# Causal attention weights loaded once per group of four heads, and the group loop written out

**Profile.** How to read it: one execution, slowest core, us unless ns; L and a number is a source line. 1 busy time by engine, 2 the same in 40 slices (tenths; PEclk the granted TensorE clock), 3 DMA queues, 4 the chain that set the end, 5 groups by cost and what they waited for, 6 DMA issues and landing times. The chain is left out here.

```text
span 2577.8 us, 47808 instructions
## 1 busy us (share of the span) xinstructions
PE 2216.7 (86%) x16033; PEld 1821.8 (71%) x16033; DVE 1779.1 (69%) x3023; ACT 1660.0 (64%) x4087; POOL 1013.5 (39%) x702
## 2 busy tenths in 40 slices
PE   5799898899889989988989984789888878988877
PEld 2588897788788878877978871567665456766634
DVE  4666676576666667665766765777876568787755
ACT  2566676576666667665766761687886348888832
POOL 3434444343344435334434433344443124444420
PEclk9899999999999999998999996898999889899989
DMA  4101101011111111111111012110110001111100
GB/s 159 29 21 26 31 21 32 21 30 23 26 31 22 32 21 26 27 26 32 21 22 31 21 32 89 24 27 20 28 24 21 0 13 26 23 24 24 24 9 33
DMA packets 113822, 75.38 MB, mean 29 GB/s; under 512 B 72579, under 2 KB 96557, under 8 KB 113077
## 3 DMA queue, kind: packets, MB, share of 16 engines
q1 hardware_dynamic: 113652, 73.24, 11.9%
HBM read 48.32 MB, written 6.55 MB: 21 GB/s over the span
## 5 line engine op out<-in xcount | busy, mean ns | idle before, releaser
L785 DVE TENSOR_TENSOR plA<-turned,phA 128x512 fp32r<-128x512 f32 (+3 forms) x512 | 285.5, 583 | 254.5 <-ACT phA L695 253.0
L843 POOL TENSOR_TENSOR qh<-qf,zero 128x512 fp32r<-128x512 f32 x130 | 135.1, 1039 | 792.5 <-DVE qf L745 772.2
L681 ACT ACTIVATE p32A<-scA,nm 128x896 f32<-128x896 f32 (+3 forms) x257 | 245.8, 956 | 257.9 <-DVE nm L772 255.2
L772 DVE TENSOR_REDUCE nm<-scA 128x1 f32<-128x896 f32 (+3 forms) x257 | 261.2, 1017 | 167.5 <-PE scA L525 147.6
L695 ACT ACTIVATE phA<-turned 128x512 fp32r<-128x512 f32 (+3 forms) x512 | 251.5, 517 | 87.1 <-PE turned L537 87.0
L1334 POOL TENSOR_TENSOR pb_l<-pb_l,rs_l 128x512 f32<-128x512 f32 x128 | 157.3, 1229 | 375.3 <-DVE rs_l L1282 375.3
L537 PE MATMUL turned<-ident,p32A 128*128 128x128 f32 x1664 | 244.8, 276 | 0.0
L1164 ACT ACTIVATE pb_l<-s_ps_l,nm_l,r_l 128x128 f32<-128x128 f32 x512 | 226.9, 459 | 0.0
L549 PE MATMUL po<-phA,vhl 128*128 128x256 f32 (+1 forms) x902 | 220.2, 282 | 0.0
L550 PE MATMUL po<-plA,vhl 128*128 128x256 f32 (+1 forms) x902 | 212.8, 282 | 0.0
L496 PE MATMUL scA<-kh,qh 128*128 128x512 f32 (+3 forms) x514 | 199.1, 387 | 11.7 <-ACT p32A L681 11.7
(11 more groups left out here) (216 smaller groups left out, 6522.7 us busy)
## 6 DMA issues: line engine op xcount, KB each, us to landing
vs_l<-v_l SPq DMA_DIRECT2D x140, 128.0 KB, 2.2
rb<-denominators SPq DMA_DIRECT2D x64, 256.0 KB, 4.2
wts<-split_weights SPq DMA_DIRECT2D x34, 384.0 KB, 4.7
wv<-split_weights SPq DMA_DIRECT2D x34, 128.0 KB, 4.0
split_weights<-whl SPq DMA_DIRECT2D x2, 2048.0 KB, 7.0
wo<-in_wo_dram SPq DMA_DIRECT2D x33, 64.0 KB, 3.8
X<-in_xT_dram SPq DMA_DIRECT2D x1, 2048.0 KB
tab_of<-in_rot_dram SPq DMA_DIRECT2D x2, 1024.0 KB
```

The lines of the kernel that those rows point to most:

```text
L681: act.activation(p32[s][u % 2][:, 0:w], sc[s][:, 0:w], ACT.Exp, bias=nm[:, s, u % 2:u % 2 + 1], accum_out=den[:, e, t:t + 1]).then_inc(exp ...
L772: dve.tensor_reduce(nm[:, s, u % 2:u % 2 + 1], sc[s][:, 0:w], AX.X, ALU.max, negate=True).then_inc(mx_ready[s], 1)
L785: dve.tensor_tensor(half_block(pl, t, j0, j1), src, half_block(ph, t, j0, j1).bitcast(F32), ALU.subtract).then_inc(pl_ready, 1)
```

**Old kernel.**

| what | value |
|---|---|
| median of three runs | 2577.47 us (2576.36 to 2590.7) |
| profiled execution: time, span | 2579.61 us, 2577.8 us |
| mean granted TensorE clock | 0.931 |
| attention loop, by the windows view 110 to 1538 us: PE, DVE, ACT, POOL busy | 1299.99, 979.38, 944.68, 593.94 us of 1428 us |
| PEclk, DMA share in that window | 0.95, 0.13 |
| whole span: PE, PEld, DVE, ACT, POOL | 86%, 71%, 69%, 64%, 39% |

**Reference program.**

```python
h = _layernorm(x, axis=-1) * (1 + ca) + sa
...
q, k, v = jnp.einsum('bsx,xAnh->Abnsh', input, w)
q = q + q_bias[:, None, :]
a = jnp.einsum('bnqh,bnkh->bnqk', q, k) * h ** (-0.5)
...
pos_scores = jnp.einsum('bnqh,nvh->bnqv', q, emb) * h ** (-0.5)
a = a + relative_causal(pos_scores)
mask = jnp.tril(jnp.ones((s, s), dtype=bool))
a = jax.nn.softmax(jnp.where(mask, a, NEG_INF), axis=-1)
o = jnp.einsum('bnqk,bnkh->bqnh', a, v).reshape(b, s, n * h)
out = o @ (out_kernel * (fan_in * fan_out) ** (-0.25)) + out_bias
```

**Change tried.** The weights `wts`, `wv` and `wo` are loaded once per group and not once per iteration. `wo` comes in the first iteration of the group (passes 0 and 1), the others for the next group in the last two: `wv` after pass 3 of iteration `r = 2`, `wts[0]` after pass 0 of `r = 3`, and `wts[1]` after pass 2 of `r = 3`. TensorE waits for them only where new ones come in. The group loop is a Python loop on all five engines, so that its four turns are written out and counts are constants.

```diff
--- before.py
+++ after.py
@@ -467,26 +467,27 @@
             load_w(1, 0)
             load_wv(0)
             load_wo(1, 0)
-            with sp.Fori(0, PAIRS // 2) as group:
+            for group in range(PAIRS // 2):
+                now, new = group, (group + 1) % (PAIRS // 2)
+
                 for r in range(B):
                     it = B * group + r
-                    now = sp.snap(group + 0)
-                    u = now if r < B - 1 else sp.snap(group + 1) & 3
-
                     for h in range(SLOT):
                         reciprocals(SLOT * it + h, h % 2)
-                        if h == 0:
+                        if (r, h) == (0, 0):
                             load_wo(0, now)
-                            load_w(0, u)
-                            load_wv(u)
-                        elif h == 1:
+                        elif (r, h) == (0, 1):
                             load_wo(1, now)
-                        elif h == 2:
-                            load_w(1, u)
+                        elif (r, h) == (2, 3):
+                            load_wv(new)
+                        elif (r, h) == (3, 0):
+                            load_w(0, new)
+                        elif (r, h) == (3, 2):
+                            load_w(1, new)
             for p in range(2):
-                sp.wait_ge(w_in[p], 16 * (ITERS + 1))
-                sp.wait_ge(wo_in[p], 16 * (ITERS + p))
-            sp.wait_ge(wv_in, 32 * (ITERS + 1))
+                sp.wait_ge(w_in[p], 16 * (PAIRS // 2 + 1))
+                sp.wait_ge(wo_in[p], 16 * (PAIRS // 2 + p))
+            sp.wait_ge(wv_in, 32 * (PAIRS // 2 + 1))
             sp.wait_ge(rb_in, 16 * (HEADS + 1))
 
         @block.tensor
@@ -571,7 +572,7 @@
             for s in range(2):
                 scores(0, s, 0, 0)
             pe.wait_ge(vl_ready, 4)
-            with pe.Fori(0, PAIRS // 2) as group:
+            for group in range(PAIRS // 2):
                 for r in range(B):
                     it = B * group + r
                     for h in range(SLOT):
@@ -589,12 +590,12 @@
                                 pe.wait_ge(qf_ready, 2 * n + 3)
                             elif u == 2:
                                 pe.wait_ge(qf_ready, 2 * n + 4)
-                                if h == 0:
-                                    pe.wait_ge(w_in[1], 16 * it + 16)
-                                elif h == 1:
-                                    pe.wait_ge(wv_in, 32 * it + 64)
-                                elif h == 2:
-                                    pe.wait_ge(w_in[0], 16 * it + 32)
+                                if (r, h) == (0, 0):
+                                    pe.wait_ge(w_in[1], 16 * group + 16)
+                                elif (r, h) == (B - 1, 1):
+                                    pe.wait_ge(wv_in, 32 * group + 64)
+                                elif (r, h) == (B - 1, 2):
+                                    pe.wait_ge(w_in[0], 16 * group + 32)
                             elif e == 0:
                                 pe.wait_ge(kl_ready, 4 * g + 6)
                             else:
@@ -643,7 +644,10 @@
                                 turn(n, u, 0)
                                 if has_product(h, u):
                                     if e == 0:
-                                        pe.wait_ge(wo_in[1 - h // 2], 16 * it + 16)
+                                        if r == 0:
+                                            pe.wait_ge(wo_in[1 - h // 2], 16 * group + 16)
+                                        elif (r, h) == (1, 0):
+                                            pe.wait_ge(wo_in[1], 16 * group + 32)
                                         pe.wait_ge(ot_ready, n + 3)
                                     pe.wait_ge(out_taken, 2 * n + 3 - e)
                                     product(po, e, 1 - h // 2)
@@ -652,7 +656,6 @@
             pe.wait_ge(pl_ready, NPARTS * HEADS + NPARTS)
             pe.wait_ge(out_taken, 2 * HEADS + 1)
             outputs((2, 4), SLOT - 1, 1)
-            pe.wait_ge(wo_in[1], 16 * ITERS + 16)
             pe.wait_ge(ot_ready, HEADS + 3)
             pe.wait_ge(out_taken, 2 * HEADS + 2)
             product(po, 0, 1)
@@ -707,7 +710,7 @@
                     take(first_bank[k % 4], k, what, c, 0, 0)
             for s in range(2):
                 exp(0, 0, s, 0)
-            with act.Fori(0, PAIRS // 2) as group:
+            for group in range(PAIRS // 2):
                 for r in range(B):
                     it = B * group + r
                     for h in range(SLOT):
@@ -801,10 +804,10 @@
                     take_v(first_bank[k % 4], c, 0, 0)
             for s in range(2):
                 maximum(0, 0, s)
-            with dve.Fori(0, PAIRS // 2) as group:
+            for group in range(PAIRS // 2):
                 for r in range(B):
                     it = B * group + r
-                    now, later = group, group if r < B - 1 else (group + 1) & 3
+                    now, later = group, group if r < B - 1 else (group + 1) % (PAIRS // 2)
                     for h in range(SLOT):
                         n, g, e = SLOT * it + h, 2 * it + h // 2, h % 2
 
@@ -862,7 +865,7 @@
             pool.sem_inc(ot_ready, 2)
             split_q(0, 1, 0)
             split_q(1, 0, 0)
-            with pool.Fori(0, PAIRS // 2) as group:
+            for group in range(PAIRS // 2):
                 for r in range(B):
                     it = B * group + r
                     for h in range(SLOT):
```

**Predicted.** The prediction took TensorE to bound the attention loop. It summed 110.5 us of wv waits, 24 us of lower clock and 16 us of loop edges to 150 us saved, 2427 us; with 5 us back, 2432 us, range 2405 to 2462.

**After the run.** The edit saved 6.8% of the run time.

The changed kernel takes 2405.83 us (median of four runs, 2401.95 to 2407.9). Its ratio to the kernel before, which took 2576.36 to 2590.7 us in four runs (median 2579.39), is 0.9318 by the means of the runs, with a 95% interval of 0.9287 to 0.9349: 6.8% faster. The profiled execution has a span of 2403.8 us against 2577.8 us, 174.0 us less.

What follows compares the result with a forecast made beforehand.

Steps and rivals of the forecast that it cites:

- the cause: Attention loop: TensorE stops once per iteration for wv, loaded late behind the reciprocals' store; 16 waits, 110.5 us.
- two of its terms: Attention loop: lower clock around the wv stops, 24 us, and the hardware loop's edges, about 16 us, both expected saved.
- a third taken off for nothing: Attention loop: 5 us expected back as short waits between scores, maxima and exponentials.
- TensorE is the bound, and the 16 waits of 110.5 us go whole: Attention loop: TensorE, busy 75.03 of 76 us, sets the pace; all 110.5 us waiting for wv disappear.
- It is the place of the load that does it: SyncE's queue: wv is issued only after pass 0's reciprocals, whose store holds the queue 10.5 us; TensorE idles 7.78 us.
- More than a pass ahead: Load of wv: the change issues it more than a pass before its use, four times instead of sixteen.
- The lower clock behind each stop costs 1.5 us, 24 us in all: TensorE around each wv stop: clock falls to 0.77 over 15 us; 1.5 us estimated per stop, 24 us total.
- the bounds 0 and 3.45 us: Limits for clock loss per wv stop: 3.45 us of full clock missing, part while TensorE was idle anyway.
- The three turns of the hardware loop cost 16 us: Hardware loop edges: 5.8 us of TensorE issue time and most of 11.7 us waiting for ScalarE; about 16 us go.
- the wait for ScalarE comes from another engine's turn: Hardware loop edges: most of TensorE's 11.7 us wait for ScalarE is taken to be the other engines' own turns.
- Some 5 us come back, because the stops let the other engines catch up: Attention loop: without stops for VectorE, ScalarE and GpSimd to catch up, short waits may show, 5 us.
- The rival: Written-out loop: code fetch pauses engines in all 64 passes, adding some 320 us, about 2750 us; slower by over 1%: 0.02.

**Why the prediction missed: the cause was right, two of its terms too small and a third taken off for nothing.**

The main cause of the gain is that TensorE no longer stops for wv, the weights of the projection of v. The kernel before issued this load behind the store of the reciprocals of pass 0, which holds SyncE's queue for 10.5 us, and needed it in the middle of pass 1; at the stop read closest TensorE had been waiting for 1.0 us when the queue moved on, and three more loads and the transfer itself came after that. TensorE, which sets the pace of the attention loop, stood idle 16 times, 110.5 us in all, and lost 38.4 us more around the same stops, most of it in matmuls at the lower clock. That is 149 of the 174 us by which the profiled span shrank. With the loads of the change alone, in the old hardware loop, the kernel took 0.9426 of the time before, 148 us less.

The prediction gave 2432 us with a range of 2405 to 2462. The measured ratio of 0.9318 makes 2401.7 us out of the 2577.47 it started from, 3 us below the range. With the interval that is 2394 to 2410 us, and the median of 2405.83 us lies just inside the range; what has to be explained are the 30 us between 2432 and 2401.7. Step by step:

- *TensorE is the bound, and the 16 waits of 110.5 us go whole.* Right. The profile after shows no wait for wv, and TensorE busy for 200.00 of 200 us at a clock of 1.00.
- *It is the place of the load that does it.* Right. With wv still loaded 16 times but issued after pass 3, the kernel took 0.943 of the time before, the same as with four loads. With four loads and wv issued one pass later it stopped four times again and took 38 us longer by the ratios (35 us by the profiled spans). "More than a pass ahead" holds in the program; in time it was 18 us, nine tenths of a pass, and enough. The store's wait was never taken away by itself, so how much of each stop is the store's and how much the three loads' ahead of wv is not shown.
- *The lower clock behind each stop costs 1.5 us, 24 us in all.* Too small, and the largest miss: each stop cost 2.4 us beyond its idle time, 38.4 us in all. It was taken near the middle of the bounds 0 and 3.45 us, which were read at one stop, and that stop is among the cheaper ones: from 493.30 to 496.77 us it runs at the pace at which matmuls of 512 columns start 0.43 us apart, where they start 0.23 us apart later, so that 1.6 of these 3.47 us are lost. Over all 16 stops the slow stretch cost 2.2 us in the mean. With the matmuls of the two kernels laid beside each other one by one, 0.24 us of each stop lies ahead of its first matmul, beside the idle time that the profile names, and 1.3 to 2.9 us lie behind it, 34.5 us in all. The Trainium skill ("TensorE: Matmul & The Clock Gate", "Part 1: The HAM clock gate") says that the clock has two levels, 1.2 and 2.4 GHz, and is set by how busy the engine has been; the trace agrees, with 0.43 against 0.23 us for the same matmul.
- *The three turns of the hardware loop cost 16 us.* Too small: 24.3 us by the timelines, 22 us (15 to 29) with the written-out loop alone. The sum had counted only idle time of TensorE (5.8 and about 11 us) and left out the slow matmuls behind it, though it had allowed for them at the stops. That the wait for ScalarE comes from another engine's turn was right, and the engine is VectorE: with VectorE alone back in the hardware loop TensorE waited three times 6.3 to 7.5 us for the exponentials, and the kernel took 24 us more.
- *Some 5 us come back, because the stops let the other engines catch up.* Wrong: nothing came back. At 78% (VectorE) and 76% (ScalarE) busy the others had room, and TensorE shows no wait at all between 110 and 1357 us.
- *The rival, that a program four times as long pauses in every pass to be fetched, 2750 us.* It did not happen: in the attention loop of the changed kernel PE has no issue time, and the loop written out alone, with the loads as before, saved 22 us. The Trainium skill ("Runtime: NRT & Kernel Launch", "Instruction fetch mechanics") says that instructions are fetched ahead in program order, block by block; the trace agrees for straight code, where 200 us stretches have no pause.

The three missed terms are 14 + 8 + 5 = 27 us, and about 5 us more were gained in small pieces along the loop (they go with the hardware loop: with it written out and the loads as before, these pieces are gone too), against 4 us lost outside it: 145 us were forecast and 174 us came, 29 us more but for rounding.

What stays open: why the slow stretch behind a stop differs from stop to stop (1.3 to 2.9 us), and what makes TensorE pause a second time 7 to 9 us behind the jump of its loop. Neither was tried by itself, and neither was a store whose wait does not hold the queue.

**What to carry to other kernels.**

Before saving transfers, look at what stands ahead of them in their queue: here one load behind a 10.5 us store that the queue waits for, and behind three other loads, cost 149 us, and issuing it at another place, with as many transfers as before, took all of it away. When a wait of the bounding TensorE goes, count its idle time and then the slow matmuls behind it, here another 35% (38.4 on 110.5 us), read from the distance of equal matmuls in the timeline. The turn of a hardware loop on an engine with room to spare is not free if another engine depends on it within the pass.

**What was not expected of the hardware.**

A store of 4 KB of reciprocals takes 10.7 us until the queue goes on (353.65 to 364.37 in the profile after), while a load of 384 KB lands 4.1 us after its issue, by the page of the profile: the store scatters 1024 values of 4 bytes. By the Trainium skill ("DMA: Bandwidth & Descriptors", "Specifications") pieces under 512 B do not reach the full rate; the trace agrees, in that 4 KB in small pieces take more than twice as long as 384 KB in long ones; that the size of the pieces is the reason was not tested.

TensorE's turn of a hardware loop is more than one pause. With TensorE alone in the loop, the three turns showed issue times of 1.79, 1.93 and 1.67 us at the jump and of 1.14, 2.77 and 0.41 us some 7 to 9 us later. Behind the first 1.79 us, a much shorter stop than those for wv, matmuls ran at the lower clock (0.63 instead of 0.40 us each); behind 1.93 and 1.67 us they did not. VectorE's turn, with VectorE alone in the loop, was a pause of 8.14 us.
